# No closing matmul of a counted group, three counts per word, ring addresses in registers, counted blocks opened by zeros

**Profile.** How to read it: one execution, slowest core, us unless ns; L and a number is a source line. 1 busy time by engine, 2 the same in 40 slices (tenths; PEclk the granted TensorE clock), 3 DMA queues, 4 the chain that set the end, 5 groups by cost and what they waited for, 6 DMA issues and landing times.

```text
span 1208.0 us, 14847 instructions
## 1 busy us (share of the span) xinstructions
PE 787.7 (65%) x2884; PEld 419.3 (35%) x2884; DVE 418.0 (35%) x1259; ACT 352.6 (29%) x724; POOL 481.9 (40%) x532
## 2 busy tenths in 40 slices
PE   5899516455445846646668895287367769855895
PEld 3656302122112413212234453144124425424564
DVE  6466406243333624424431313011301411320446
ACT  2333518153332623413312320112022113112241
POOL 7000360634445154261356456460725363564200
PEclk9999658786667977866779998597678969876998
DMA  6212230212222022131133122230312122234303
GB/s 188 70 36 70 88 96 1 86 44 62 59 66 70 18 81 60 36 91 32 53 131 122 57 76 86 62 90 16 96 31 83 48 87 58 68 89 70 36 1 106
DMA packets 47630, 82.20 MB, mean 68 GB/s; under 512 B 14274, under 2 KB 31699, under 8 KB 47574
## 3 DMA queue, kind: packets, MB, share of 16 engines
q0 software_dynamic: 23040, 62.95, 18.8%
q1 hardware_dynamic: 22272, 15.15, 4.2%
q10 hardware_dynamic: 2262, 3.42, 0.8%
HBM read 71.46 MB, written 9.75 MB: 67 GB/s over the span
## 4 chain that ended last, share of the span: by engine, by line
PE 41%; issue 21%; another core or an unknown queue 14%; DVE 9%; DVEq 8%; ACT 5%; ACTq 2%; DMA 0%; PEldq 0%
PE BIG L872 12%; PE AG L978 6%; PE BIG L1016 5%; PE SM L923 4%; PE BIG L830 4%; DVE oh_key L1346 3%; DVEq L1346 3%; PE SM L1047 2%; ACT oh_row L711 2%; PE SM L844 2%; PE AG L844 2%; DVEq L1357 2%; PE BIG L811 1%; ACTq L711 1%
## 5 line engine op out<-in xcount | busy, mean ns | idle before, releaser
L627 POOL DMA_INDIRECT ring<-message_table,rows x480 | 458.7, 956 | 658.1 <-PE AG L978 392.3
L1016 PE MATMUL BIG<-oh_key,oh_row 128*128 x572 | 157.3, 399 | 178.7 <-issue 112.2
L1346 DVE TENSOR_SCALAR oh_key<-iota,lists 128x400 f16 x572 | 158.2, 331 | 248.3 <-issue 165.4
L978 PE MATMUL AG<-ring,onehot 128*128 x564 | 157.0, 410 | 57.5 <-issue 36.5
L1016 PEld LDWEIGHTS BIG<-oh_key,oh_row 128*128 x572 | 60.6, 106 | 268.5 <-issue 252.3
L711 ACT ACTIVATE oh_row<-iota,lists 128x128 f32 x320 | 104.2, 390 | 114.9 <-issue 71.5
L872 PE MATMUL BIG<-fT,half_a 128*128 128x512 f32 (+1 forms) x192 | 92.3, 638 | 65.3 <-ACT fT L777 54.1
L1374 DVE TENSOR_TENSOR onehot<-dst,iota_b 128x512 f16 x141 | 59.3, 425 | 197.9 <-PE AG L978 96.0
L978 PEld LDWEIGHTS AG<-ring,onehot 128*128 x564 | 65.0, 116 | 142.2 <-issue 116.9
L872 PE MATMUL BIG<-half_b,half_a 128*128 128x512 f32 (+2 forms) x200 | 80.7, 559 | 23.7 <-ACT late L759 19.1
L923 PE MATMUL SM<-half_b,late 128*128 128x256 f32 x400 | 94.4, 389 | 0.9 <-ACT late L782 0.9
(11 more groups left out here) (206 smaller groups left out, 658.7 us busy)
## 6 DMA issues: line engine op xcount, KB each, us to landing
ring<-message_table,rows POOLq DMA_INDIRECT x480
message_table<-late SPq DMA_DIRECT2D x10, 512.0 KB, 3.5
out<-X SPq DMA_DIRECT2D x24, 128.0 KB
X<-in_x SPq DMA_DIRECT2D x5, 512.0 KB, 5.9
half_a<-in_f ACTq DMA_DIRECT2D x1, 1024.0 KB
half_b<-in_f ACTq DMA_DIRECT2D x1, 1024.0 KB, 5.7
message_table<-late SPq DMA_DIRECT2D x2, 384.0 KB, 2.9
half_a<-in_w_ih_t ACTq DMA_DIRECT2D x1, 768.0 KB
```

What stands on the lines that cost most here:

```text
L627: nc.gpsimd.indirect_dma_start(ring[:, to * W:(to + 1) * W], None, table, bass.IndirectOffsetOnAxis(ap=rows4[:, k:k + 1], axis=0)).then_in ...
L978: mm = nc.tensor.matmul(AG[b % 2][:, :], tile_of(hots, j), rows[:, 2 * j * W:2 * (j + 1) * W].bitcast(F16), start=not more and j == 0, sto ...
L1016: mm = nc.tensor.matmul(b[:, 0:GC], rows[:, 2 * j * P:2 * (j + 1) * P].bitcast(F16), keys[:, 2 * j * GC:2 * (j + 1) * GC].bitcast(F16), st ...
L1346: last = nc.vector.tensor_scalar(ones_of[:, j, :], iota16[:, :], key4[:, j:j + 1], float(-g * GC), ALU.subtract, ALU.is_equal)
```

**Timings so far.**

| what | value |
|---|---|
| time, median of 3 runs | 1203.21 us (1201.92 to 1205.84) |
| time of the profiled execution | 1209.82 us |
| its span | 1208.0 us |
| mean granted TensorE clock | 0.818 of full speed |
| TensorE matmul busy | 787.7 us (65%), 2884 matmuls |
| TensorE weight load busy | 419.3 us (35%) |
| VectorE busy | 418.0 us (35%) |
| ScalarE busy | 352.6 us (29%) |
| GpSimd busy | 481.9 us (40%) |

**Computes.**

```python
x = x + gnn(layernorm(x), src, dst, rel)      # messages, sum by dst, gates, three linear layers
x = x + ffn(layernorm(x))                     # top half minus one of the rows, gelu, two linear layers

def gnn(feat, src, dst, rel):
    for r in range(2):                        # relu(relu(S W.T + b) W.T + b), by relation
        msgs = where(rel == r, edge_nn(feat[src], W_rel[r], b_rel[r]), msgs)
    agg = segment_sum(msgs, dst)
    i, f, g, o = split(agg @ W_ih.T + b_ih + b_hh, 4)
    hn = sigmoid(o) * tanh(sigmoid(i) * tanh(g))
    return relu(relu(hn @ W1.T + b1) @ W2.T + b2) @ W3.T + b3
```

**Modification.** The counted groups lose the 2-column matmul that closed them: ScalarE works out how many visits have been made (`visits_done`) and waits on the semaphore of the key tiles instead. The plan holds three counts per word, for groups and for blocks (before: two per group word, one block's halves per word), so a word is read for every third one. The counts are taken apart while the opening visit's matmuls run (`meanwhile`). TensorE keeps the byte addresses of the current and next quad and row tile in registers. Blocks 0 to 4 are opened by one 512-column matmul of zeros instead of a visit of four; block 4 takes its first quad as an ordinary visit. AHEAD has new numbers and the dense products stand one group later. Left out of the diff are the constants (PACK and TRIO, both 3), the making of the plan's words on VectorE ahead of 133 us, the one-step shift of the dense products (`2 <= i < PIECES + 2` for `1 <= i <= PIECES`, their sum at `PIECES + 3`), and `filled`, which numbers the signals of big_full now that counted groups give none.

```diff
@@ -55,13 +57,13 @@
     BITS = 4
     CAND = 1 << BITS
     ROUNDS = 32 // BITS
-    AHEAD = (1, 1, 2, 2, 3, 3, 4, 4, 4, 8, 11, 15, 20, 30, 32, 37, 46, 47, 56, 62, 64, 67, 70, 72, 73,
-             74, 74, 74, 75, 76, 78, 78, 78, 80, 80, 82, 82, 82, 83, 83, 86, 86, 87, 87, 87, 88, 90, 90, 91, 91)
+    AHEAD = (0, 0, 0, 0, 0, 0, 0, 1, 2, 5, 9, 15, 22, 31, 33, 47, 49, 56, 57, 60, 67, 68, 70, 71, 73,
+             74, 74, 74, 76, 76, 78, 78, 78, 78, 79, 82, 82, 82, 83, 83, 86, 86, 87, 87, 87, 88, 90, 90, 91, 91)
     SHARE = 5
     SCALE = 64.0
     MAX_TILES = 2048 // P
     AB = 8
-    assert PACK == 2 and GB % PACK == 0 and QP < BYTE and HG % PACK == 0 and HG <= 64 and GC <= 512 and HOT <= 4
+    assert QP < BYTE and HG <= 64 and GC <= 512 and HOT <= 4
     assert D == 256 and CENTER <= 2048 and NB * P < PAD_DST and 3 * TW <= NB * P and (QP + RQ) * 4 <= TW
 
     assert sum(SIZES) == NB and max(SIZES) == 4
@@ -720,11 +725,17 @@
             def rows_of(w):
 
                 word = act.value_load(plan[0:1, 1, w:w + 1], min_val=0, max_val=BYTE ** PACK - 1)
-                more = (word >> 8) + (word & (BYTE - 1))
+                parts = [act.snap((word >> (8 * k)) & (BYTE - 1), min_val=0, max_val=BYTE - 1) for k in range(PACK)]
+                for k, m in enumerate(parts):
+                    parts_of[w * PACK + k] = m
+                more = sum(parts[1:], parts[0])
                 with act.If(more > 0):
                     with act.Fori(0, more):
                         make_rows()
 
+            parts_of = {}
+            visits_done = act.alloc_register("act_visits_done")
+            act.reg_mov(visits_done, KR)
             make_rows()
             rows_of(0)
             act.wait_ge(bias_ready, 1)
@@ -732,11 +743,14 @@
             for kind, s in steps_of:
                 if kind == "counts":
                     g, i = s // GB, s % GB
-                    if s % PACK == 1 and s + 1 < HG:
+                    if (s + 1) % PACK == 0 and s + 1 < HG:
                         rows_of((s + 1) // PACK)
                     if i == 0 and g >= 2:
                         act.wait_ge(sm_full, at[("sm", "dense", g - 2)] + 1)
-                    b = big("counts", s)
+                    b = BIG[at[("big", "counts", s)] % 4]
+                    act.reg_mov(visits_done, act.snap(visits_done, min_val=1, max_val=HG * QP + HG + KR) + parts_of[s] + 1)
+                    act.wait_ge(hot_used[1], visits_done)
+                    act.sem_inc(rows_seen, 1)
                     nc.scalar.activation(counts(g)[:, i * GN:(i + 1) * GN, :],
                                          b[:, 0:GC].rearrange("p (n a) -> p n a", a=A), ACT.Copy).then_inc(big_free, 1)
                 elif kind == "dense":
@@ -944,7 +958,7 @@
             pe.wait_ge(sm_free, L2_ITEMS)
             pe.wait_ge(weights_in, 16 * N_LOADS)
             pe.wait_ge(plan_ready, 1)
-            pe.sem_inc(released, RQ)
+            pe.sem_inc(released, RQ - 1)
             pe.sem_inc(oh_used, OR)
             pe.sem_inc(rows_used, RR)
             pe.sem_inc(hot_used[0], KR)
@@ -957,19 +971,24 @@
             hot_seen = pe.alloc_register("pe_hot_seen")
             key_at = pe.alloc_register("pe_key_at")
             rows_in = pe.alloc_register("pe_rows_in")
-            for reg, value in ((quads_in, 2), (seen, 1), (onehot_at, 8 * P), (hot_seen, 1), (key_at, 8 * GC), (rows_in, 2)):
+            this_quad = pe.alloc_register("pe_this_quad")
+            next_quad = pe.alloc_register("pe_next_quad")
+            this_row = pe.alloc_register("pe_this_row")
+            next_row = pe.alloc_register("pe_next_row")
+            for reg, value in ((quads_in, 1), (seen, 1), (onehot_at, 8 * P), (hot_seen, 1), (key_at, 8 * GC), (rows_in, 2),
+                               (this_quad, 0), (next_quad, 8 * W), (this_row, 8 * P), (next_row, 16 * P)):
                 pe.reg_mov(reg, value)
-            blocks_of, groups_of = {}, {}
+            blocks_of, groups_of, parts_of = {}, {}, {}
 
             def tile_of(quad, j):
                 return quad[:, 2 * j:8 * P - 6 + 2 * j].bitcast(F16)[:, 0::4]
 
-            def visit(b, more):
+            def visit(b, more, meanwhile=None):
                 pe.wait_ge(oh_ready, seen)
-                if more or b == 0:
-                    pe.wait_ge(landed, quads_in if more else 1)
-                quad = pe.snap(quads_in, min_val=2, max_val=NB * QP)
-                at_quad = pe.snap(((quad if more else quad - 1) % RQ) * (8 * W), min_val=0, max_val=(RQ - 1) * 8 * W)
+                if more:
+                    pe.wait_ge(landed, quads_in)
+                at_quad = pe.snap(next_quad if more else this_quad, min_val=0, max_val=(RQ - 1) * 8 * W,
+                                  guaranteed_mod_val=0, out_of_modulus=8 * W)
                 at_hots = pe.snap(onehot_at, min_val=0, max_val=(OR - 1) * 8 * P,
                                   guaranteed_mod_val=0, out_of_modulus=8 * P)
                 rows = ring_bytes[:, ds(at_quad, 8 * W)]
@@ -979,20 +998,36 @@
                                           start=not more and j == 0, stop=False, skip_group_check=True)
                     if more and j == 0:
                         mm.then_inc(released, 1)
+                    if j == 1 and meanwhile:
+                        meanwhile()
                 mm.then_inc(oh_used, 1)
                 pe.reg_add(seen, seen, 1)
                 pe.reg_mov(onehot_at, (at_hots + 8 * P) % (OR * 8 * P))
                 if more:
                     pe.reg_add(quads_in, quads_in, 1)
+                    pe.reg_mov(this_quad, at_quad)
+                    pe.reg_mov(next_quad, (at_quad + 8 * W) % (RQ * 8 * W))
 
             def segment(b, rest):
 
                 if not rest:
-                    blocks_of[b] = pe.value_load(plan[0:1, 7, b:b + 1], min_val=0, max_val=BYTE * BYTE - 1)
+                    if b % TRIO == 0:
+                        blocks_of[b // TRIO] = pe.value_load(plan[0:1, 7, b // TRIO:b // TRIO + 1], min_val=0,
+                                                             max_val=BYTE ** TRIO - 1)
                     if b >= 2:
                         pe.wait_ge(agg_done, b - 1)
-                    visit(b, False)
-                more = blocks_of[b] & (BYTE - 1) if rest else blocks_of[b] >> 8
+
+                    def parts():
+                        m = pe.snap((blocks_of[b // TRIO] >> (8 * (b % TRIO))) & (BYTE - 1), min_val=0, max_val=BYTE - 1)
+                        parts_of[b, True] = pe.snap(m >> 1, min_val=0, max_val=BYTE - 1)
+                        parts_of[b, False] = pe.snap((m + 1) >> 1, min_val=0, max_val=BYTE - 1)
+                    if b > HOT:
+                        visit(b, False, parts)
+                    else:
+                        nc.tensor.matmul(AG[b % 2][:, :], zeros[:, 0:P], zeros[:, 0:1].broadcast_to([P, W]), start=True, stop=False,
+                                         skip_group_check=True)
+                        parts()
+                more = parts_of[b, rest]
                 with pe.If(more > 0):
                     with pe.Fori(0, more):
                         visit(b, True)
@@ -1000,12 +1035,12 @@
                     nc.tensor.matmul(AG[b % 2][:, 0:2], zeros[:, 0:P], zeros[:, 0:2], start=False, stop=True,
                                      skip_group_check=True).then_inc(agg_full, 1)
 
-            def count_visit(g, b, more):
+            def count_visit(g, b, more, meanwhile=None):
                 pe.wait_ge(hot_ready[0], hot_seen)
                 if more or g == 0:
                     pe.wait_ge(rows_ready, rows_in if more else 1)
-                row = pe.snap(rows_in, min_val=2, max_val=HG * QP + 1)
-                at_rows = pe.snap(((row if more else row - 1) % RR) * (8 * P), min_val=0, max_val=(RR - 1) * 8 * P)
+                at_rows = pe.snap(next_row if more else this_row, min_val=0, max_val=(RR - 1) * 8 * P,
+                                  guaranteed_mod_val=0, out_of_modulus=8 * P)
                 at_keys = pe.snap(key_at, min_val=0, max_val=(KR - 1) * 8 * GC, guaranteed_mod_val=0, out_of_modulus=8 * GC)
                 rows = row_bytes[:, ds(at_rows, 8 * P)]
                 keys = key_bytes[:, ds(at_keys, 8 * GC)]
@@ -1013,29 +1048,37 @@
                     if h:
                         pe.wait_ge(hot_ready[1], hot_seen)
                     for j in (2 * h, 2 * h + 1):
-                        mm = nc.tensor.matmul(b[:, 0:GC], rows[:, 2 * j * P:2 * (j + 1) * P].bitcast(F16), keys[:, 2 * j * GC:2 * (j + 1) * GC].bitcast(F16),
+                        mm = nc.tensor.matmul(b[:, 0:GC], rows[:, 2 * j * P:2 * (j + 1) * P].bitcast(F16),
+                                              keys[:, 2 * j * GC:2 * (j + 1) * GC].bitcast(F16),
                                               start=not more and j == 0, stop=False, skip_group_check=True)
                         if more and j == 0:
                             mm.then_inc(rows_used, 1)
```

(80 more changed lines are left out.)

**Predicted.** Issue (instruction fetch and register work), not arithmetic, was taken to bound 133 to 617 us. Savings of 16, 6, 7 and 14 us, about 43 us, less 5 us for ScalarE gave 38 us: 1165 us, range 1130 to 1198 us.

**Outcome.** Run time went up by 2.8%.

The kernel after took 1238.77 us (median; 1234.57 to 1247.36), the kernel before 1205.31 us beside it: a ratio of 1.0275, with 1.0246 to 1.0304 as its 95% interval. It is 33 us slower, where 1165 us was forecast. The profiled execution took 1239.71 us.

A forecast was written before the change was run, and what follows sets the result against it.

The forecast's parts named there:

- the part behind 617 us: After 617 us: order of visits hardly changes, gathers wait for TensorE as before (219.8 us), so the saving reaches the end.
- 43 us of instructions: 133 to 617 us: closing matmuls 16 us, opening visits 6 us, plan-word reads 7 us, address arithmetic 14 us.
- issue is 33.6% of the chain: 133 to 617 us: issue is some 163 us of the chain of waits, against 13.3% for the counted matmuls.
- So instructions fetched and register work, not arithmetic, set the pace.: 133 to 617 us: drawn from idle behind nothing visible, 252 us before TensorE's counted visits, 164 us on VectorE.
- 5 us more on ScalarE: Extra register work and a register wait on ScalarE, off the path except ahead of dense products: 5 us lost.
- the 7 us for reads: TensorE drops 26 plan-word reads and VectorE about as many; at 0.5 us each, half exposed, 7 us saved.
- TensorE's address arithmetic: Over some 280 visits it moves behind the matmuls; at 0.05 us exposed each, 14 us saved.
- half of TensorE's savings: Half of 64 closing matmuls at 0.5 us taken as on the path, 16 us; plan-word reads also half exposed.
- The strongest way to the other side: Later ring visits (block 7's rest, block 8) leave gathers behind, ScalarE holds up banks: 40 us waiting against 30 saved, 1213 us.

**Why the prediction was wrong.**

Forecast were 38 us less, measured were 33 us more (1205.31 to 1238.77 us, 1.0275). Two steps of the prediction failed. It had the part behind 617 us keep its length; behind the last dense product that part grew from 565.6 to 600.3 us. And it had 43 us of instructions come off the path ahead of there; none of that could be measured.

The main cause of the 33 us is two numbers of AHEAD, the tuple that says after how many bundles of the other work the visits to each gathered block stand. The change with block 10's opening visits after bundle 64 instead of 67, and block 11's rest after 72 instead of 71, is as fast as the kernel before (1.0014, 0.9980 to 1.0048), and with the first of them alone put back it took 1.0122. The new AHEAD put into the old kernel, with nothing else of the change, gave 1.0277. The whole change with the old AHEAD gave 0.9998 (0.9967 to 1.0029).

How two places cost 33 us: GpSimd may gather into a quad of the ring (four tiles of rows) once TensorE has visited it, that is, multiplied it into its block's sums. With the old places block 10's first four quads were visited ahead of the 50 dense products, and the 12 gathers that this set free ran under those products, 11 us of plain matmuls with little to be handed between engines. With the new ones all seven of its quads are visited behind them, and 24 gathers run in a row under the first gates, where every step passes from TensorE to ScalarE to VectorE. In the second half of that run and just behind it two of the gate activations start 7.0 and 5.6 us after the one before has ended, instead of 1.03 us, and TensorE stands still for 16.8 us. One bundle less for block 11 joins two more runs of 12 into one of 24, with a stall of 12.0 us. The 28.8 us of the two stalls, less the 3.0 us that stood at the first place before, are 26 of the 35 us by which the part behind the dense products grew. Of the other 9 us, 4 lie between the last dense product and the first gate matmul, where block 10's opening visits now stand; for the other 5 no cause is shown.

Point by point:

- *No engine is saturated between 133 and 617 us; issue is 33.6% of the chain.* That was read rightly. The step that failed comes next: *"So instructions fetched and register work, not arithmetic, set the pace."* The profile gave an idle time with no releaser, and I put it down to the amount of register work. Most of it was the gathers: with them left out, the same register instructions of the same program took 37 ns at the median and 47 ns at most on the counted matmuls' line (1382 ns with gathers), and the kernel took 849.6 instead of 1225.6 us. TensorE's idle time on that line that is put down to issue fell from 364.5 to 107.2 us. TensorE did not wait for gathered data in that time: no wait for a quad began less than 2.6 us after it had landed. What taking single instructions away beside the gathers can win did not show in any run.
- *About 43 us less work, 5 us more on ScalarE.* Hardly any of it came: 4.3 us with the gathers out of the way (849.6 to 845.3 us), and nothing that can be measured with them and the old places, where the counted matmuls took 484 us from the first to the last against 483 us. In the change as it is they ended at 624.6 us, 8 us later than before. The counts were right (75 matmuls and 26 reads of plan words less on TensorE), but the prices were not. A read of a plan word took 0.30 us at the median on TensorE, where 0.5 us was assumed; and the 7 us for reads price the 26 of TensorE alone, though VectorE's 27 were named beside them (13 us for both at the assumed price). TensorE's address arithmetic did not move behind the matmuls for nothing: its fused register instructions rose from 1477 to 1652, and all its register and branch instructions, with no gather to slow them, from 170 to 179 us. And VectorE, which makes the keys of each counted visit, has as much to do as before: 143 visits of four keys of 0.32 us, and about the same number of register instructions (2191 and 2186). I took half of TensorE's savings as lying on the path; without gathers the counted matmuls took 4 us less from the first to the last, and the blocks opened ahead of them started them 4.4 us later.
- *After 617 us the order of visits hardly changes, so that part keeps its length.* This is where the time was lost, and the step that gave the result its sign. The numbers moved by little (3 bundles and 1 bundle), but what counts is what they move across: the three bundles were the dense products.
- *The strongest way to the other side* named the new places of the visits and came to 1213 us, but looked at the wrong entries (blocks 7 and 8, inside the counted part, whose new places cost nothing that shows: with only blocks 10 and 11 put back the time was 1.0014) and the wrong effect (gathers left behind). The gathers were bunched.

How a gather holds up engines that neither wait for it nor share its queue is shown in its effect and not in its means. Slow register and branch instructions, mostly of 0.70 us, come on TensorE, VectorE, ScalarE and SyncE (not on GpSimd, which issues the gathers), from about 4 us into a run of gathers to at most 4 us behind it. The signals between engines are late too: the semaphore updates that released the last three gate activations are recorded 5 to 14 us behind the last gate matmul, by its modelled end, where before they came within 0.02 us. The slowing outlasts the last gather's row, which is 0.95 us long: 21 of the 139 slow instructions on TensorE began behind a run, all within 4 us. The Trainium skill, Perfetto Trace Analysis, section "DMA Instruction — SWDGE (GPSIMD)", says that the profiler's end of such an instruction is when the descriptors are written and not when the data has moved. By that rule transfers go on behind a run, and the trace agrees: a quad was passed on as landed 1.7 to 5.1 us after the row of its last gather (1.8 us at the median). Which resource is held up (by the writing of descriptors or by the transfers; the signals or the fetch of instructions) no run here tells.

**What to carry to other kernels.**

When every engine idles at once with no releaser, look at what the one busy engine does, here GpSimd with its indirect gathers, before pricing register work. A schedule's number is judged by what it moves a transfer under. Here gathers cost least beside a long stretch of plain matmuls and in runs of 12, and most in runs of 24 and 28 beside chains that pass from engine to engine. When a change brings new schedule constants with new code, time them apart: one run of each half told here that one half was worth nothing measurable and the other made the time 1.0277 of before.

**What was new of the hardware.**

- Runs of indirect gathers on GpSimd (0.95 us each, one every 1.25 us, 128 rows of 1 KB) slow the sequencers of the other engines: 139 of TensorE's 1978 register and branch instructions took 0.6 us or more, mostly 0.70 us, where none did without gathers (37 ns at the median on the counted matmuls' line). Activations with 1.03 us between them had 5.6 and 7.0 us. It begins about 4 us into a run and outlasts it by up to 4 us. In the stretches of gathers between 625 and 735 us the 16 DMA engines were 22 to 28% busy in the kernel before, and 46% in the one that has a plain load of 1 MB beside it.
- The cost is 376 us of 1226 us in this kernel. TensorE's granted clock was 0.818 with gathers and 0.962 without, and its same 2884 matmuls were busy for 787.7 and 725.6 us, so matmuls that took longer account for at most 62 of the 376 us.
